# Turning the sorted rows of a mixture-of-experts layer by VectorE block transposes and SBUF-to-SBUF transfers

## The diff under test

For groups 3 to 17 the TensorE transposes are left out. After normalising, VectorE transposes the rows in blocks of 32x32 (row_blocks) into the buffer bands; SyncE sends four strips of 32 partitions from there to hn (rows_turned), and ScalarE and VectorE read hn instead of PSUM. The columns of hn come in another order of tokens (by 32-token strip, then slot); the gelu writes the hidden layer in the order by slot again. The buffers bands and hn are those of the GNN stage, used again.

```diff
+        BANDED = 3
+
+        def arrived(sg):
+
+            return sum(QP * 16 for k in range(BANDED, sg + 1) if k % 2 == sg % 2)
+
+        def strip(o, sg):
+
+            return o[:, 0:cols(sg)].rearrange("p (s g t) -> p s g t", s=QP, t=SUB)
+
+        def by_slot(o, sg):
+
+            return o[:, 0:cols(sg)].rearrange("p (g s t) -> p s g t", s=QP, t=SUB)
...
+            def rows_turned(sg):
+
+                b, n = sg % 2, slots(sg) * SUB
+                sp.wait_ge(e_blk, sg - BANDED + 1)
+                hold(sp, e_xlo, sg - 1)
+                for q in range(QP):
+                    sp.dma_start(hn[:, b, q * n:(q + 1) * n],
+                                 bands[q * SUB:(q + 1) * SUB, b, 0:QP * n]).then_inc(e_col[b], 16)
+
             sp.wait_ge(tab_ok, 1)
             sp.wait_ge(g_early, EARLY * GR * 16)
             for sg in range(RING):
                 load_rows(sg)
+            rows_turned(3)
 
             sp.wait_ge(t_ends, 1)
...
-            for sg in range(RING, EARLY_SG):
-                load_rows(sg)
-
+            rows_turned(4)
             sp.wait_ge(tab_ok, 2)
             sp.wait_ge(g_late, (GROUPS - EARLY) * GR * 16)
             sp.wait_ge(pad_ok, (E + 1) * 16)
             for sg in range(EARLY_SG, SGROUPS):
                 load_rows(sg)
+                if sg > EARLY_SG:
+                    rows_turned(sg - 2)
+            for sg in range(SGROUPS - 2, SGROUPS):
+                rows_turned(sg)
...
-                if inside(s + 1, SGROUPS):
+                if inside(s + 1, BANDED):
                     turned_rows(s + 1)
...
+            def slot_gelus(sg, chunks):
+                for k in chunks:
+                    hold(act, e_w1, sg * KC + k + 1)
+                    of = strip(HB[k][:], sg) if sg >= BANDED else by_slot(HB[k][:], sg)
+                    nc.scalar.activation(by_slot(HT[:, sg % 2, k, :], sg), of, ACT.Gelu,
+                                         bias=b1c[:, k:k + 1]).then_inc(e_h, 1)
...
-                act.wait_ge(e_t, sg + 1)
-                nc.scalar.activation(hT_hi[:, sg % 2, 0:n], pT[:, 0:n], ACT.Copy).then_inc(e_xhi, 1)
+                if sg < BANDED:
+                    act.wait_ge(e_t, sg + 1)
+                else:
+                    act.wait_ge(e_col[sg % 2], arrived(sg))
+                of = pT[:, 0:n] if sg < BANDED else hn[:, sg % 2, 0:n]
+                nc.scalar.activation(hT_hi[:, sg % 2, 0:n], of, ACT.Copy).then_inc(e_xhi, 1)
...
-                gelus(s % 2, s, range(KC), e_w1, e_h, cols(s))
+                slot_gelus(s, range(KC))
...
-                tt(hT_lo[:, sg % 2, 0:n], pT[:, 0:n], hT_hi[:, sg % 2, 0:n].bitcast(fp32), ALU.subtract).then_inc(e_xlo, 1)
+                of = pT[:, 0:n] if sg < BANDED else hn[:, sg % 2, 0:n]
+                tt(hT_lo[:, sg % 2, 0:n], of, hT_hi[:, sg % 2, 0:n].bitcast(fp32), ALU.subtract).then_inc(e_xlo, 1)
...
-                hold(dve, e_t, sg - 1)
+                if sg - 2 < BANDED:
+                    hold(dve, e_t, sg - 1)
...
+            def row_blocks(sg):
+
+                b, n = sg % 2, slots(sg)
+                dve.wait_ge(e_xn, sg * GR + n)
+                hold(dve, e_col[b], arrived(sg - 2))
+                nc.vector.transpose(bands[:, b, 0:cols(sg)].rearrange("p (j g t) -> p j g t", j=QP, t=SUB),
+                                    xn[:, b, 0:cols(sg)].rearrange("p (g i j) -> p j g i", g=n, j=QP)).then_inc(e_blk, 1)
...
                     rows_normal(s + 2)
+                    if s + 2 >= BANDED:
+                        row_blocks(s + 2)
```

More of the change, by code:

```diff
@@ L196, in build @@
         e_home = sem("e_home")
+        e_blk, e_col = sem("e_blk"), [sem("e_col"), sem("e_col_odd")]
         e_out = [e_out] + [sem(f"e_out{n}") for n in range(1, SETS)]
@@ L961, in turned_high, with gelus @@
                 nc.scalar.activation(hT_hi[:, g % 2, :], pT[:], ACT.Copy).then_inc(g_xhi, 1)
-            def gelus(hb, s, chunks, ready, done, n=NT):
+            def gelus(hb, s, chunks):
                 for k in chunks:
-                    hold(act, ready, s * KC + k + 1)
-                    nc.scalar.activation(HT[:, hb, k, 0:n], HB[k][:, 0:n], ACT.Gelu, bias=b1c[:, k:k + 1]).then_inc(done, 1)
+                    hold(act, g_w1, s * KC + k + 1)
+                    nc.scalar.activation(HT[:, hb, k, :], HB[k][:], ACT.Gelu, bias=b1c[:, k:k + 1]).then_inc(g_h, 1)
+            def slot_gelus(sg, chunks):
[4 more added lines that the diff above has]
+                                         bias=b1c[:, k:k + 1]).then_inc(e_h, 1)
             HB = (pR, pZ, pGH, pGI)
@@ L975, in gate_step @@
                 if s == GROUPS:
-                    gelus(0, 0, (0, 1), e_w1, e_h)
+                    slot_gelus(0, (0, 1))
                     expert_high(1)
@@ L979, in gate_step @@
                     hold(act, g_lg, s - 1)
-                    gelus(s % 2, s, (0, 1), g_w1, g_h)
+                    gelus(s % 2, s, (0, 1))
                 if s == 0:
@@ L991, in gate_step @@
                 if inside(s, GROUPS):
-                    gelus(s % 2, s, (2, 3), g_w1, g_h)
+                    gelus(s % 2, s, (2, 3))
                 if s == GROUPS:
-                    gelus(0, 0, (2, 3), e_w1, e_h)
+                    slot_gelus(0, (2, 3))
             def expert_high(sg):
                 n = cols(sg)
-                act.wait_ge(e_t, sg + 1)
-                nc.scalar.activation(hT_hi[:, sg % 2, 0:n], pT[:, 0:n], ACT.Copy).then_inc(e_xhi, 1)
+                if sg < BANDED:
[4 more added lines that the diff above has]
+                nc.scalar.activation(hT_hi[:, sg % 2, 0:n], of, ACT.Copy).then_inc(e_xhi, 1)
             def step(s):
                 hold(act, e_y, (s - 1) * GR)
-                gelus(s % 2, s, range(KC), e_w1, e_h, cols(s))
+                slot_gelus(s, range(KC))
                 if inside(s + 1, SGROUPS):
```

## The computation

```python
x = x + gnn(layernorm(x), adj, ...)        # x: (64, 128, 128), 3 GRU layers over a graph
xf = layernorm(x).reshape(-1, 128)         # 8192 tokens of 128 channels
H = gelu(xf @ W1 + b1)                     # hidden width 512
probs = softmax(H @ Wg + bg)               # 8 experts
assign = argmax(probs)
out = sum over e of where(assign == e, probs[:, e] * (H @ Wd[e] + bd[e]), 0)
x = x + out
```

## The kernel as it stood

| | |
|---|---|
| median of 3 runs | 548.46 us (546.31 to 550.02) |
| the profiled execution | 551.34 us, span in the trace 549.6 us |
| granted TensorE clock, mean | 0.952 |
| PE busy | 490.9 us (89%) |
| DVE busy | 371.1 us (68%) |
| ACT busy | 305.1 us (56%) |
| POOL busy | 378.0 us (69%) |
| chain that ended last | PE 67%, DVE 9%, issue 7%, POOL 4%, ACT 4% |

### Profiler output for the unedited kernel

The page is one execution under the profiler, slowest core; times in us unless marked ns, Lnnn a source line. Parts: engine busy times, 40 slices in busy tenths (PEclk is TensorE's granted clock), DMA queues, the critical chain, the costliest instruction groups (busy, mean ns, idle before and its releaser), DMA issues.

```text
span 549.6 us, 10179 instructions
## 1 busy us (share of the span) xinstructions
PE 490.9 (89%) x3055; PEld 397.4 (72%) x3055; DVE 371.1 (68%) x1153; ACT 305.1 (56%) x547; POOL 378.0 (69%) x351
## 2 busy tenths in 40 slices
PE   8999999999999999999976796786797979896983
PEld 5788888888877888888754564554586869795873
DVE  5798787999799898988785464644563635353642
ACT  3867966587665976677864473543332434332421
POOL 4499978998889989988657645635445533645565
PEclk9999999999999999999989887977798979899999
DMA  8413553122621111111201101123212322222010
GB/s 227 123 58 92 158 157 103 49 58 63 198 86 53 46 57 39 58 54 44 58 26 45 43 33 45 50 71 94 64 50 72 104 63 64 68 73 70 29 41 19
DMA packets 65013, 39.96 MB, mean 73 GB/s; under 512 B 9260, under 2 KB 61616, under 8 KB 64960
## 3 DMA queue, kind: packets, MB, share of 16 engines
q1 hardware_dynamic: 59040, 29.99, 19.2%
q0 software_dynamic: 4320, 8.93, 4.7%
q10 hardware_dynamic: 1600, 0.40, 0.3%
HBM read 17.12 MB, written 10.04 MB: 49 GB/s over the span
## 4 chain that ended last, share of the span: by engine, by line
PE 67%; DVE 9%; issue 7%; POOL 4%; another core or an unknown queue 4%; ACT 4%; SPq 2%; DMA 1%; POOLq 0%; DVEq 0%; ACTq 0%
PE bank L535 14%; PE bank L537 14%; PE bank L536 13%; PE bank L763 11%; PE bank L566 5%; PE bank L700 3%; ACT adj_i L966 3%; DVE hT L1134 2%; POOL diff L405 1%; PE bank L749 1%; PE bank L657 1%; POOL diff L407 1%; SPq L318 1%; DVE cand L1125 1%
## 5 line engine op out<-in xcount | busy, mean ns | idle before, releaser
L966 ACT ACTIVATE adj_i<-bank,b1c 128x512 f32<-128x512 f32 (+1 forms) x136 | 87.6, 685 | 145.9 <-remote 76.7
L502 POOL DMA_INDIRECT sorted_rows<-xrow,pos x64 | 62.1, 971 | 62.1 <-issue 54.3
L405 POOL TENSOR_TENSOR diff<-hT,n_sb 128x512 f32<-128x512 f32 x48 | 77.6, 1618 | 17.6 <-ACT n_sb L861 17.6
L763 PE MATMUL bank<-wd_sb,adj_i 128*128 x568 | 72.3, 284 | 11.1 <-issue 8.4
L763 PEld LDWEIGHTS bank<-wd_sb,adj_i 128*128 128x128 f32 x568 | 69.4, 200 | 13.3 <-issue 13.3
L535 PE MATMUL bank<-hT_hi,w_hi 128*128 128x512 f32 (+1 forms) x136 | 62.9, 463 | 7.7 <-ACT adj_i L966 4.7
L407 POOL TENSOR_TENSOR diff<-z_sb,diff 128x512 f32<-128x512 f32 x48 | 63.3, 1320 | 3.8
L513 POOL DMA_INDIRECT out_dram<-cand,home x39 | 38.6, 989 | 38.2 <-DVE cand L1428 29.0
L535 PE MATMUL bank<-ag_hi,wf_hi 128*128 128x512 f32 x144 | 58.9, 409 | 1.8 <-DVE ag_lo L1121 1.8
L536 PE MATMUL bank<-hT_lo,w_hi 128*128 128x512 f32 (+1 forms) x136 | 57.6, 423 | 3.2 <-issue 3.2
L537 PE MATMUL bank<-hT_hi,w_lo 128*128 128x512 f32 (+1 forms) x136 | 57.5, 423 | 2.1 <-issue 2.0
(11 more groups left out here) (179 smaller groups left out, 1075.6 us busy)
## 6 DMA issues: line engine op xcount, KB each, us to landing
bands<-hT SPq DMA_DIRECT2D x192, 64.0 KB, 2.2
adj_i<-sorted_rows SPq DMA_DIRECT2D x71, 72.0 KB
xrow<-in_x_dram SPq DMA_DIRECT2D x16, 256.0 KB, 3.1
adj_i<-in_adj_dram SPq DMA_DIRECT2D x16, 256.0 KB, 3.3
sorted_rows<-xrow,pos POOLq DMA_INDIRECT x64
sorted_rows<-padrow SPq DMA_DIRECT2D x9, 72.0 KB
out_dram<-cand,home POOLq DMA_INDIRECT x39
bd_bc<-in_L_ffn_bd_dram SPq DMA_DIRECT2D x1, 512.0 KB, 3.4
```

What stands on the lines that cost most here:

```text
L405: nc.gpsimd.tensor_tensor(diff[:, b, :], hT[:, g, :], n_sb[:, b, :], ALU.subtract).then_inc(diff_ok, 1)
L502: nc.gpsimd.indirect_dma_start(out=sorted_rows, out_offset=bass.IndirectOffsetOnAxis(ap=pos[:, g, j:j + 1], axis=0), in_=xrow[:, g * GR + ...
L763: last = nc.tensor.matmul(o, HT[:, sg % 2, k, j * P:(j + 1) * P], wd_sb[:, bass.ds(at + k * P, P)], start=(k == 0), stop=(k == KC - 1))
L966: nc.scalar.activation(HT[:, hb, k, 0:n], HB[k][:, 0:n], ACT.Gelu, bias=b1c[:, k:k + 1]).then_inc(done, 1)
```

## Expected

VectorE's round through the strips, 7.4 us against TensorE's old 6.81, was to pace about twelve groups: 7 us dearer, less 4 to 5 us of overlapped stalls, about +2 to +3 us: 551 us, range 541 to 562.

## Measured

The edit cost 3.0% of the run time.

The changed kernel took 565.84 us (median of 10 runs, 563.32 to 569.08) against 549.14 us of the kernel before (10 runs beside it). The ratio is 1.030, with a 95% interval of 1.027 to 1.034: slower by 16.7 us by the medians. The forecast had been 551 us, 541 to 562.

The account below looks back on a forecast made before the run.

Parts of the forecast that it names:

- the ring: VectorE's split to next split, via normalising, block transpose, strips, rounding: 7.4 us against 6.81, pacing about twelve groups, 7 us dearer.
- what leaves TensorE: From the fourth group on, 59 dropped transposes at about 0.11 us: at most 6.5 us leave, step 6.81 to 6.37 us.
- handovers: Passing work between engines in the round from split to split: about 0.3 us of its 7.4 us.
- the block transpose's price: VectorE's transpose of one group's blocks, counted at 0.70 us in the 7.4 us round.
- The sum: Whole kernel: 7 us dearer rounds, 4 to 5 us back from stalls, last three groups little: about +2 to +3 us.
- strips queue behind row loads: Slower case: strips behind row loads and scatters, dearer split, 8 us round, 560 us; slower by over 1% had chance 0.35.
- the ring's slack: About 1 us per group, overlapping several multi-microsecond stalls of TensorE's issue in this stage: 4 to 5 us back.
- the permuted gelu: The gelu writing the hidden layer in slot order writes the same amount and should cost nothing.
- The fear that the split would cost more: VectorE's split with both operands in SBUF costs more, as part of the slower case of 560 us.

## Afterwards

### Why the prediction was wrong

The forecast was 551 us, about no change; the measured time is 565.8 us, slower by 3%.

**The main cause.** TensorE's rows now depend on strips that arrive late. With block transposes and strips still made, but the rows taken from TensorE's transposes, the kernel took 553.6 us instead of 565.8: 12.3 us of the 16.7 us by the medians, 11 us by the ratios to the kernel before (1.030 and 1.010), hang on waiting for the strips. Two things make them late. One is the ring on VectorE (split a group, normalise and block-transpose the next, four strips, round, split): with normalising and blocks put ahead of the split the kernel took 559.7 us, 6.1 us less. The other is SyncE's queue, in which strips, pad rows and row loads stand in one order: with the strips moved to ScalarE's queue as well it took 554.2 us, another 5.5 us by the medians. The second step alone is within the noise of its four runs, but ScalarE's 22.1 us of waiting for strips went with it, and the two steps together, 11.7 us, are clear of the noise.

**Right: what leaves TensorE.** I expected 59 transposes at 0.11 us (0.44 us for four) to leave it, and its step to fall from 6.81 to 6.37 us. With normalising and blocks ahead of the split and the strips on ScalarE's queue, undisturbed steps of 6.37 us do stand in the trace. In the changed kernel the shortest was 7.6 us, and no kernel with the new path was faster than the one before, so as a gain in time it never showed.

**Right in kind: the ring.** I put this ring at 7.4 us. Measured undisturbed it is 7.6 us (splits at 455.25 and 462.83 us in the changed kernel's trace). The term that was off is the block transpose, 1.10 us instead of 0.70. The 0.3 us that I had added for handovers, for which no run shows a price, came out at nothing and hid part of that: the pieces alone, 1.12 + 1.10 + 4.0 + 0.64 + 0.69, make 7.55 us. I took the block transpose's price from the GNN stage, where it reads 32 neighbouring floats; here it reads every fourth float. The Trainium skill, page "SBUF — State Buffer", section "Door 1: The DMA port swizzle", says that "consecutive accesses to the same 16-byte line hit full bandwidth" and that each access that crosses to a new line pays a penalty. A step of four floats is 16 bytes and so reaches a new line at each access, and the trace agrees with a cost of that kind (1.10 against 0.70 us for the same 128x512 floats). No run here changed the step alone.

**The step that failed: the queue in front of the strips.** The sum had SyncE free whenever blocks are ready. It is not. At the start of the stage the strips of group 4 were ready to go at 410.07 us and were issued at 424.17 us, behind eight pad-row transfers, and those of group 5 stood 2.1 us behind row loads (431.74 to 433.82). From group 3 to group 6 the kernel lost 12.3 us. Not all of that is the queue: 3.45 us are ScalarE's wait for the strips of group 4 and 3.3 us were lost on group 5, but 5.6 us are a longer stall in front of ScalarE's gelus of group 3, which does not end with a strip. In the four rounds after group 6 a round took 8.0 us in place of the ring's 7.6, which is 1.2 us over the old step of 6.8 where the sum had 0.6. In one of them the strips were held up by 0.35 us (ready at 465.75, issued at 466.10): SyncE needs 2.5 us for four strips and then 3.4 to 5.5 us until the next four row loads are issued. What the rest of those 0.4 us is stays open. Put at nothing in the sum, the queue was worth 5.5 us by the medians when the strips were moved off it, within the noise of those runs. I had named "strips queue behind row loads" as the way to a slower kernel, at 560 us, and still given the middle to a free queue.

Order alone does not mend this. With the strips of group 4 ahead of the pad rows the kernel took 572.6 us, about 7 us more than the changed one, because the pad rows started 13 us later, and the row loads and the strips of group 5 behind them 8 us later. The intervals of these two overlap, but with normalising and blocks ahead of the split the same move cost 6.6 us (559.7 to 566.3), clear of the noise. With the new path only from group 5 on it took 562.5 us, within the noise of the changed kernel, since the strips of group 5 then waited in the same place.

The Trainium skill, page "DMA: Bandwidth & Descriptors", section "Issuing engines are not separate DMA queues", says that issuing from several engines saves only the time on the sequencer, which is usually small beside the transfer. Here it was not small: 2.5 us of issue for four strips against 2.1 us from the last one's issue to its landing, and in front of the strips of group 4 another 14 us of other issues.

**Failed too: two smaller terms.** I took 4 to 5 us back because TensorE's stalls of issue would fall into the ring's slack. In the profiled pair something like it is seen (from group 6 to group 16 both kernels need 84 us, the new one with rounds of mostly about 8 us), but these two executions are 10.6 us apart and the timed medians 16.7 us, so the credit was at best partial. And I put the new work itself at nothing: with blocks and strips made and not used the kernel was still 3.2 us above the kernel before by the medians, 5.5 us by the ratio. The waits had a price of their own that I left out too: after its waits of 2.6 to 4.7 us TensorE's matmuls ran at 0.63 us instead of 0.40, at a granted clock of 0.50, the level of 1.2 GHz, instead of 1.00, the level of 2.4 GHz. The hidden layers after the first two of these waits took 4.4 and 4.2 us instead of 2.9, which is 2.8 us together.

**Right: the permuted gelu costs nothing.** It took 0.68 to 0.69 us before and after. The fear that the split would cost more with both operands in SBUF was unfounded, 0.69 us in both.

**What stays open.** About 3 to 5.5 us remain in both best variants: blocks and strips made but unused, and strips used from ScalarE's queue. Candidates are VectorE's 1.1 us more a group, row loads that start later, and the stall where the stage begins. No run took them apart. That stall stood in all traces; from the split of group 3 to that of group 4 it took 12.6 us in the kernel before, 16.6 with blocks and strips unused and 17.0 with the new path from group 5 on, but 12.0 with the strips on ScalarE's queue. These are single traces, and what makes the stall longer is open. How much of the stretch with pad rows is theirs alone was not isolated either, since moving them moves the row loads.

### What to carry to other kernels

Work taken off the busiest engine pays only if what replaces it is ready in time: write down the whole ring from an engine's instruction back to the same instruction of the next group, with issue times, and compare it with the old step; if it is longer, move the producer ahead of the consumer in the engine's order before anything else (here 6 us for changing the order of two blocks of lines). Count the issuing engine as an engine: list what stands in its queue ahead of the new transfers, the waits of those entries included, above all where one stage hands over to the next. But do not take the lateness of a transfer for its cost: strips 14 us late cost 3.45 us, since what had to come before their use was late too. A cheap test of latency against contention is to make the new work and not use it.

### What the runs showed of the hardware

- A block transpose of 128x512 floats took 0.70 us reading neighbouring floats and 1.10 us reading every fourth.
- Four 64 KB strips within SBUF took SyncE or ScalarE mostly 2.5 us to issue, and the last landed 2.1 us after its issue.
- After a wait of 4.73 us TensorE's matmuls of 512 columns took 0.63 us at a granted clock of 0.50; the last ones of the same hidden layer took 0.40 us at 1.00.
- Around the change of stages, between 408 and 422 us of the changed kernel's trace, the pieces in which SyncE read pad addresses and issued pad rows followed each other at 0.7 us each, and eight pad-row transfers took 14 to 20 us to issue in every kernel, while TensorE stood in stalls of issue too and ScalarE's gelus of one group waited 16.8 us (11.2 us in the kernel before). I had taken such transfers for cheap.
